# Layer 1's last tile by itself through norm and maxima, statistics and norms a tile at a time, a function table loaded elsewhere

## What was changed

- ("stats", ...), ("norm", ...), ("last_stats", ...) and ("last_norm", ...) take one tile each. They move out of their place ahead of the second maximum into three places of a step, given by `between(i, z)`: z=0 behind the first subtraction of "rest", z=1 behind the second, z=2 behind the third (ahead of the next tile's first maximum).
- With z=0: last_stats(i-5), last_norm(i-9), and with t=1 from step 13 a peak of four tiles. With z=1 and z=2: one tile's statistics each with t=1 and 2, one tile's norm each with t=3 and 0.
- +eps and power still come once for four tiles, but the last group is parted into tiles 28 to 30 and tile 31, also for the peaks, of which there are now nine.
- The statistics of layer 1's group 1 move into the expert stage, behind unit c=24 of group 7; in step 0 the norms of group 1 are made.
- Gather 30 uses bank 7 instead of 6. For tile 31 DVE adds the bias, not POOL.
- ACT issues a one-column Silu as soon as the constants are set, ahead of group 0's transposes. POOL's first rounding waits for "sg" 2 in place of 1, and for "x2" 31.

```diff
-                if g == 7 and c in (8, 12, 16, 20):
-                    EXPERTS.append(("stats1",) if c == 8 else ("norm", 8) if c == 12 else ("turn", 8, c // 4 - 4))
+                if g == 7 and c in (8, 12, 16, 20, 24):
+                    EXPERTS.append(("stats1", c // 24) if c in (8, 24) else ("norm", 8) if c == 12 else ("turn", 8, c // 4 - 4))
...
+    def between(i, z):
+        g, t = divmod(i, 4)
+        o = []
+        if z == 0:
+            if 0 <= i - 5 < 31:
+                o.append(("last_stats", i - 5))
+            o += [("last_norm", j) for j in (range(i - 9, i - 8) if 9 <= i < 33 else range(2 * i - 42, 2 * i - 40) if 33 <= i < 35 else ())]
+            if i >= 13 and t == 1 or i == 35:
+                o.append(("peak", (i - 13) // 4 if i < 35 else 6))
+        elif t in (1, 2) and g < 6:
+            o.append(("stats", 4 * g + 8 + 2 * (t - 1) + z - 1))
+        elif t == 3 and g < 6:
+            o.append(("norm", 4 * g + 8 + z - 1))
+        elif t == 0 and g < 7:
+            o += [("norm", 4 * g + 4 + n) for n in ((2 * z - 2, 2 * z - 1) if i == 0 else (z + 1,))]
+        return o
...
-        if g < 7 and t < 2:
-            ATTEND.append((("stats", "norm")[t], g + 1))
-        if i >= 8 and t in (0, 2, 3):
-            ATTEND.append((("last_stats", None, "last_norm", "peak")[t], g - 2))
...
             ATTEND += [("flip", i - 2, 1), ("rest", i - 2, 0)]
+        ATTEND += between(i, 0)
...
             ATTEND += [("flip", i - 2, 2), ("rest", i - 2, 1)]
+        ATTEND += between(i, 1)
...
             ATTEND.append(("rest", i - 2, 2))
+        ATTEND += between(i, 2)
...
+    i = ATTEND.index(("gather", NT - 1))
+    ATTEND[i:i] = [("last_norm", j) for j in range(28, 31)]
+    ATTEND += [("last_stats", 31), ("peak", 7), ("last_norm", 31), ("peak", 8)]
...
+        def stats_tile(i, done, part):
+            if aggregated:
+                W.after(aggregated[-1])
+            W.after(W.own(e.bn_stats(st6[:, i % 4, :], xs[:, i, :])))
+            aggregated.append(W.own(e.bn_aggr(mv[:, i, :], st6[:, i % 4, :])))
+            if part:
+                lo, hi = part
+                W.after(aggregated[-1])
+                ts(rst[:, lo:hi], mv[:, lo:hi, 1], EPS, None, ALU.add).then_inc(S[done], 1)
...
+                if j == 31:
+                    W.wait_ge("y1", 32)
+                    W.after(W.own(tt(y, y, bo1B, ALU.add)))
...
         W.wait_ge("const", 14)
+        fn(s[:, 16:17], nmg, ACT.Silu)
         whole(0)
...
-        W.wait_ge("x2", 32)
+        W.wait_ge("x2", 31)
         W.wait_ge("const", 14)
-        W.wait_ge("sg", 1)
+        W.wait_ge("sg", 2)
         whole(1)
```

More of the change, by code:

```diff
@@ L470, in emit @@
     assert at == len(SIDE)
-    ATTEND += [("last_stats", 7), ("last_norm", 7), ("peak", 7)]
-    ATTEND.insert(ATTEND.index(("gather", NT - 1)), ("early_stats", 7))
+    i = ATTEND.index(("gather", NT - 1))
+    ATTEND[i:i] = [("last_norm", j) for j in range(28, 31)]
+    ATTEND += [("last_stats", 31), ("peak", 7), ("last_norm", 31), ("peak", 8)]
+    for what, n0 in (("stats", 8), ("norm", 4), ("last_stats", 0), ("last_norm", 0), ("peak", 0)):
+        assert [x[1] for x in ATTEND if x[0] == what] == list(range(n0, 9 if what == "peak" else 32)), what
+    PARTED = {4 * g + 3: (4 * g, 4 * g + 4) for g in range(7)}
+    PARTED.update({30: (28, 31), 31: (31, 32)})
+    PART = {j: n for n, (lo, hi) in enumerate(PARTED.values()) for j in range(lo, hi)}
     POOLED = [n for n in range(46) if n % 6 in (1, 4)]
@@ L899, in gather1 @@
             b, T_ = j // 8, PTL[j % 3]
-            claim(6)
+            bk = av_bank(j)
+            claim(bk)
             W.wait_ge("ph", 3 * j + 3)
@@ L904, in gather1 @@
                 r_ = 128 if c < 9 else 80
-                m = mm3(bank(6)[:, 0:256], [T_[z][0:r_, c, :] for z in range(2)], [VW[b][0:r_, z, c, :] for z in range(2)],
+                m = mm3(bank(bk)[:, 0:256], [T_[z][0:r_, c, :] for z in range(2)], [VW[b][0:r_, z, c, :] for z in range(2)],
                         c == 0, c == 9)
             m.then_inc(S["av"], 1)
-            empty[6] = [("y1", j + 1)]
+            empty[bk] = [("y1", j + 1)]
         def flip(j, n):
@@ L1512, in vector @@
             elif x[0] == "stats1":
-                W.wait_ge("my", DONE[0] + 2)
-                stats(0)
+                W.wait_ge("my", DONE[x[1]] + 2)
+                stats(x[1])
             elif x[0] == "widen":
@@ L1571, in vector @@
             elif x[0] == "stats":
-                W.wait_ge("my", DONE[x[1]] + 2)
-                stats(x[1])
+                W.wait_ge("my", DONE[x[1] // 4] + 2)
+                stats_tile(x[1], "var", (x[1] - 3, x[1] + 1) if x[1] % 4 == 3 else None)
             elif x[0] == "norm":
-                g = x[1]
+                g = x[1] // 4
                 W.wait_ge("rstd", 16 + g + 1)
                 W.wait_ge("xT", 2 * (22 + g))
[L1578 to L1585, removed]
+                normed_tile(mxh, x[1], "xn")
             elif x[0] == "last_stats":
-                W.wait_ge("x2", 4 * x[1] + 4)
-                stats(x[1], "fvar", first=3 if x[1] == 7 else 0)
+                if x[1] < 31:
+                    W.wait_ge("x2", x[1] + 1)
+                stats_tile(x[1], "fvar", PARTED.get(x[1]))
             elif x[0] == "last_norm":
-                g = x[1]
-                W.wait_ge("frstd", g + 1)
+                g = x[1] // 4
+                W.wait_ge("frstd", PART[x[1]] + 1)
                 if g > 1:
                     W.wait_ge("wt", 11)
-                normed(XH[g], g, "fxn")
+                normed_tile(XH[g], x[1], "fxn")
             elif x[0] == "peak":
-                W.wait_ge("fxn", 4 * x[1] + 4)
-                W.own(red(am[:, 4 * x[1]:4 * x[1] + 4], XH[x[1]], ALU.max, apply_absolute_value=True))
+                lo, hi = list(PARTED.values())[x[1]]
+                W.wait_ge("fxn", hi)
+                W.own(red(am[:, lo:hi], XH[lo // 4][:, lo % 4:lo % 4 + hi - lo, :], ALU.max, apply_absolute_value=True))
             elif x[0] == "side":
@@ L2105, in gpsimd @@
                 e.memset(sw, 1.0).then_inc(S["const"], 1)
[L2106 to L2110, removed]
+            elif x[0] == "stats" and x[1] % 4 == 3:
+                rstd(x[1] // 4, 16 + x[1] // 4, "var", "rstd")
+            elif x[0] == "last_stats" and x[1] in PARTED:
+                lo, hi = PARTED[x[1]]
+                W.wait_ge("fvar", PART[x[1]] + 1)
+                power(rst[:, lo:hi], hi - lo, "frstd")
+            elif x[0] == "gather" and x[1] < 31:
                 j = x[1]
```

11 lines of the change are left out of this document (8 added, 3 removed).

## What the kernel has to compute

```python
x = x + tanh(g_ffn[0]) * L0_ffn(layernorm(x))
x = x + tanh(g_xattn[1]) * L1_xattn(layernorm(x), ctx)     # softmax over 77 context rows, 16 heads, then @ Wo + bo
x = x + tanh(g_ffn[1]) * L1_ffn(layernorm(x))

# L1_ffn begins with
scale = sigmoid(clip_x) * max(abs(x)) / 127                # one maximum over all 32 tiles
xq    = clip(round(x / scale), -128, 127) * scale
gate, up = xq @ Wg.T, xq @ Wu.T                            # weights rounded in the same way
h     = fake_quant(silu(gate) * up, clip_down)
```

## The kernel as it stood

| | |
|---|---|
| median of 3 runs | 2252.91 us (2245.07 to 2253.26) |
| the profiled execution | 2253.94 us, span 2252.0 us |
| busy | PE 90%, DVE 75%, ACT 54%, POOL 30% of the span |
| mean granted PE clock | 0.947 |
| expert stage, until about | 1818 us |
| attention of layer 1 | 1818 to 2128 us |
| feed-forward of layer 1 | 2128 to 2252 us |

### Its profile

How to read it: one execution, slowest core, us unless ns; L and a number is a source line. 1 busy time by engine, 2 the same in 40 slices (tenths; PEclk the granted TensorE clock), 3 DMA queues, 4 the chain that set the end, 5 groups by cost and what they waited for, 6 DMA issues and landing times.

```text
span 2252.0 us, 39227 instructions
## 1 busy us (share of the span) xinstructions
PE 2034.2 (90%) x14922; PEld 1249.5 (55%) x14922; DVE 1690.1 (75%) x2819; ACT 1221.1 (54%) x2884; POOL 669.1 (30%) x520
## 2 busy tenths in 40 slices
PE   7797889888977999999989999999999988799796
PEld 3454555555545444444456666666666656577543
DVE  5887686776879889976067777777778767677698
ACT  2455876858855666555523333333333366677485
POOL 0305877768767531000000000000000023244353
PEclk6898999999987999999999999999999999899997
DMA  4232000000000565554586666666666660000002
GB/s 119 69 108 61 1 2 1 2 1 3 21 20 1 177 237 225 203 215 173 218 225 196 205 190 200 202 192 195 205 189 199 203 196 1 1 1 2 1 1 75
DMA packets 134331, 255.34 MB, mean 113 GB/s; under 512 B 17868, under 2 KB 62785, under 8 KB 134017
## 3 DMA queue, kind: packets, MB, share of 16 engines
q1 hardware_dynamic: 113616, 185.05, 27.5%
q10 hardware_dynamic: 20529, 67.79, 7.6%
HBM read 169.28 MB, written 82.44 MB: 112 GB/s over the span
## 4 chain that ended last, share of the span: by engine, by line
PE 59%; DVE 21%; ACT 11%; POOL 4%; issue 3%; DMA 1%; SPq 1%; ACTq 0%; DVEq 0%; POOLq 0%
PE ps L490 57%; DVE arena L1012 7%; DVE arena L1021 6%; ACT arena L1963 5%; DVE arena L1015 4%; PE ps L498 3%; ACT arena L1713 2%; POOL arena L2067 2%; DVE arena L1018 2%; DVE arena L1028 2%; POOL arena L2028 1%; ACT arena L1971 1%; SPq L2158 1%; DMA arena<-in_Wk 1%; POOL arena L2080 1%
## 5 line engine op out<-in xcount | busy, mean ns | idle before, releaser
L490 PE MATMUL ps<-arena 128*128 128x512 f16 (+13 forms) x13708 | 1911.1, 297 | 132.5 <-DVE arena L1012 25.9
L490 PEld LDWEIGHTS ps<-arena 128*128 128x128 f16 (+7 forms) x13708 | 1111.0, 102 | 849.3 <-issue 115.0
L1012 DVE TENSOR_TENSOR arena<-arena 128x512 f32<-128x512 f32 (+6 forms) x991 | 714.4, 753 | 145.1 <-ACT arena L1921 92.4
L1713 ACT ACTIVATE arena<-ps,arena 128x512 f32<-128x512 f32 (+3 forms) x512 | 342.3, 687 | 192.1 <-PE ps L490 161.3
L1012 DVE TENSOR_TENSOR arena<-ps,arena 128x512 f16<-128x512 f32 (+11 forms) x440 | 238.6, 567 | 242.9 <-ACT arena L1717 92.3
L2028 POOL TENSOR_TENSOR arena<-arena 128x4 f32<-128x4 f32 (+3 forms) x50 | 83.8, 1676 | 1108.1 <-DVE arena L1015 1106.9
L1921 ACT CAST arena<-arena 128x512 f16<-128x512 f32 x256 | 158.2, 618 | 436.1 <-DVE arena L1012 431.7
L2067 POOL TENSOR_TENSOR arena<-arena 128x512 f16<-128x512 f32 (+1 forms) x288 | 350.8, 1240 | 65.0 <-ACT arena L1713 63.8
L1713 ACT ACTIVATE arena<-ps 128x512 f16<-128x512 f32 (+1 forms) x512 | 275.2, 610 | 89.2 <-PE ps L490 85.2
L498 PE MATMUL ps<-arena 128*128 128x128 f32 (+4 forms) x1214 | 193.0, 287 | 80.4 <-DVE arena L1012 26.3
L1021 DVE TENSOR_REDUCE arena<-ps 128x1 f32<-128x1024 f32 (+5 forms) x246 | 225.0, 921 | 41.9 <-PE ps L490 39.4
(11 more groups left out here) (81 smaller groups left out, 459.0 us busy)
## 6 DMA issues: line engine op xcount, KB each, us to landing
wide_scratch<-arena ACTq DMA_DIRECT2D x128, 512.0 KB, 2.6
arena<-share_scratch SPq DMA_DIRECT2D x512, 128.0 KB, 3.8
arena<-wide_scratch SPq DMA_DIRECT2D x128, 512.0 KB, 4.8
mq_scratch<-arena SPq DMA_DIRECT2D x16, 308.0 KB
vw_scratch<-arena SPq DMA_DIRECT2D x32, 154.0 KB
arena<-mq_scratch SPq DMA_DIRECT2D x16, 308.0 KB, 6.4
arena<-vw_scratch SPq DMA_DIRECT2D x8, 576.0 KB, 6.9
arena<-in_x SPq DMA_DIRECT2D x4, 1024.0 KB, 9.8
```

What stands on the lines that cost most here:

```text
L490: return e.matmul(o, l, r, start=start, stop=stop, skip_group_check=True)
L1012: return e.tensor_tensor(o, a, b, op)
L1713: return e.activation(o, i, f, bias=bias, scale=scale)
```

## A guess before measuring

An ACT-DVE loop was taken to bound the attention steps, with PE directly below. Stage 6.8, experts -0.4, tail 1.5 + 1.4 + 0.85 + 0 sum to 10.1 us off, giving 2243; range 2234 to 2253, the forecast's own 2238 to 2248.

## On the chip

Change in run time: -0.62%.

The changed kernel takes 2242.07 us (median of 5 runs, 2230.01 to 2242.43) against 2252.91 for the kernel before (5 runs, 2245.07 to 2256.22): ratio 0.9938, 95% interval 0.991 to 0.9966. That is 10.8 us, 0.5%; the forecast was 2243, a gain of 10. The profiled execution took 2242.07, its span is 2240.0, at a mean granted clock of 0.949.

The account below looks back on a forecast made before the run.

Parts of the forecast that it names:

- (a): Attention steps with t=0: removing two groups' statistics from ahead of the second maximum gains 14.8 us in sum.
- (d): Attention, behind the third subtraction: statistics, +eps and norms put there lengthen the ACT-DVE loop, costing 11.3 us.
- (e): Attention, behind the first subtraction: 1.05 us is free; peaks and weight roundings overfill it, costing 7.6 us.
- (c): Start of the attention stage: moving group 1's statistics to the expert stage and its norms into step 0 gains 2.7 us.
- (f): Tail, last gathers: gather 30 in bank 7 spares waits for DVE to empty bank 6, gaining 1.5 us.
- (g): Tail, end of gather 31 to last maximum: treating tile 31 separately makes it 4.5 us, a gain of 1.4.
- (h): Tail, POOL's rounding waits for both DVE instructions ("sg" 2), so the second runs without POOL beside it: 0.85 us gained.
- (i): Tail, function table load of 1.28 us moves to ACT's idle time, off the chain: gain 0, between 0 and 1.28.
- R1: Rival: gains not eaten, as lone statistics cost 0.42, the clock stays up and the table load counts; 2237, chance 0.15.
- R2: Rival: engine collisions move with the norms, which wait out POOL's add or power; 7 us more, 2250, chance 0.1.
- R3: Rival: no change, the attention stage nets zero and only the tail's 3.4 us remains; 2249.5, chance 0.1.
- R4: Rival: slower, DVE's longer loop leaves PE waiting and its clock falls in t=1 and t=2 steps; 2265, chance 0.05.

Follow-up runs that it names:

- early slots: Changed kernel with peaks and all work behind the third subtraction moved behind the next tile's first maximum and reciprocal, +eps separately: 2226.36 us, ratio 0.987; run again, 2238.25 us.

## Looking back

### Why the prediction was right

The total of 2243 was right within a microsecond, and most terms came out in their own intervals. That the total came so near is in part luck, as the sum at the end of this section shows.

- **(a), (b), (d), (e), the stage.** Forecast net, with (c), 6.8; measured 6.33 + 0.63 ahead of reciprocal 0 = 7.0. The steps named came out: 7.70, 9.92, 9.17, 7.66 for 7.8, 9.8, 9.2, 7.7; steps 25 to 28 9.36, 8.42, 7.33, 7.38 for 9.3, 8.4, 7.34, 7.4; the waits 1.42, 2.23, 2.45 for 1.4, 2.2, 2.5 and 0.82 for 0.86. The model of a loop ACT to DVE with fixed free places holds, and early slots, built on nothing else, bears it out. Where it is off is step 13 (12.36, where 13.80 - 1.65 + 0.86 gives 13.0) and (e), whose peak is worth 0.92 to 0.95 when moved away rather than 0.86.
- **The lone statistic.** It costs what I took, 0.54: in step 17 it starts at 1984.79 and the maximum behind it at 1985.34, 0.55 later. From its start to its follower's it was 0.47 at 2116.79, about as in the earlier trace rows. The rule that a semaphore between chained DVE instructions costs nothing (the Trainium skill, VectorE: DVE Perf Modes, "The DRAIN you can't avoid") again doesn't agree with the row.
- **(c).** Forecast 2.7; measured 0.63 ahead of reciprocal 0 and 1.75 in step 1. The latter is net of one tile's statistics, 0.54, put back there and costed in (d), so (c) is 2.9.
- **Experts.** The statistics of group 1 stand at 1773.05, and PE was busy 19.48 of the 20 us around them: a cost of about 0.5 for a forecast of 0.4.
- **(f), (g), the tail.** 1.5 + 1.4 forecast, 1.41 + 1.62 measured. In (g) the power of one column took 0.55, not 1.02; the accumulate behind the three norms was 0.8 late, as forecast.
- **(h), "sg" 2.** The mechanism came out, and its worth can't be read from the profiled pair. DVE's second rounding fell from 1.51 to 0.70, and PE's transposes began 0.8 sooner, but the head got 0.23 longer. The clock rose later in that execution: PE took 10.6 us from its first unit to the fifth where it took 9.6. That is the scatter of the clock, not the diff: the five other executions with this head took 14.97 to 15.37, the three with the old wait 16.15 to 16.98. With the clock up the term measured 0.79 for 0.85. What the prediction lacked is a range for it: I had costed the units by the row of before as if the moment of the rise came along with the work.
- **(i), the load.** Forecast 0, between 0 and 1.28. Measured with the clock up 0.2; at the low clock not to be told from 0. The reason given holds: PE's units, not the Silu, set the fifth unit. The place was wrong: the load is at 2107.11, right behind the one for the Sigmoid, and not just ahead of the Silu (2118.47, about 2129 on the time axis of before). By the Trainium skill (ScalarE: Activation LUTs, "What ACT_TABLE_LOAD costs") a switch would cost 2.66 us, 1.38 of it a drain; the first Silu moved by 1.28 alone, so the row doesn't show the drain.

So of 10.1 forecast, the four intervals and the experts' 0.5 give 9.3; the missing 0.8 is (h), 1.1 short in this pair, less small surpluses elsewhere. The profiled execution also began the expert stage of layer 0 1.0 us sooner and the attention 2.5 sooner, neither by any part of the diff that I could name. The medians differ by 10.8, but they hold this early part too, which alone moves single executions by up to 16 us. So it is luck that they fit 10.1 this closely; what the diff is shown to do are the intervals. The rivals: R1 and R2 would have shown as a stage several microseconds from 277; it lay between 277.4 and 278.3 in all seven kernels with this order. R3 is true of steps 16 to 31 alone (0.6), false of the stage. R4's clock falls are in none of the steps from 14 on (1.00). Among steps 1 to 15 it did fall below 0.9 in five: 0.82, 0.78, 0.80, 0.76 and 0.87 in steps 2, 3, 7, 10 and 13, where before it was 0.81, 0.77, 0.74 and 0.77 in 1, 3, 10 and 13. So the sign "the clock falls in more than two attention steps" came, and was no sign of being wrong: four steps had it before the change. The fall that is new in step 2 left it at the forecast length (0.75 longer, for 0.76); step 7, 0.65 longer for 0.3 to 0.4, may hold some of the other.

The larger lesson of the case stands in the forecast's own terms: 25.7 us removed from one place, 18.9 paid back in others. One of the places filled, behind the third subtraction, had no free time at all in the settled steps, while in the one emptied, ahead of the second maximum, DVE now stands idle for 1.84 us in step 16. Early slots gives each place what it holds and gains 12.9 more.

### What to carry to other kernels

Where two engines take turns, list the free time of each place in the turn and fill each up to it: spreading the work over all places was no better here than heaping it in one (34.45 us for steps 16 to 19, 34.18 before). On a machine whose clock moves, compare intervals inside the trace that belong to the change, not totals, and read the granted clock of both before a microsecond is credited. When a wait is shortened just ahead of a stretch at the low clock, one execution doesn't tell what it is worth: read several with the same code there, or keep the clock up by idle matmuls.

### What the runs showed of the hardware that I had not expected

- A function table can be loaded long before the instruction that needs it is free to run: the load stood at 2107.11, right behind the last instruction ahead of it, and its Silu ran at 2118.47 after 10.07 us idle. It need not be so: the load ahead of the first Silu came only after 1.17 us of waiting for PE, before the change and without the early Silu (2122.99). What decides this was not tested.
- The granted clock fell in gather 28 in 4 of 11 executions with the new tail (30 matmuls in 5.11 us at a granted clock of 0.67, where others took 3.46) and lengthened the tail from 20.3 to 21.9; early slots, in both its executions, was one of them.
- POOL's power over one, three and four columns took 0.55, 0.86 and 1.02 to 1.11: one column costs half of four.
- Norms of 256 columns on DVE that start 0.15 to 0.17 us ahead of POOL's long multiply go one of two ways. Either one of them waits for the whole multiply (2.57 for two, 3.22 for four in six steps up to 14), or the multiply waits for them (3.23 instead of 2.25 in seven steps from 17 on, where the four norms took 1.28). What decides it was not tested.
